# P and K u as plain float32 matmuls on parts of the TensorE array, in a graph-attention kernel

### What does this kernel compute?

```python
z_l, z_g, v = h @ W_lang.T, h @ W_grav.T, h @ W_V.T
zn = z_l / max(norm(z_l), EPS)
A_l = max(zn @ zn.T, 0) * not_eye
d2 = max(sq + sq.T - 2 * z_g @ z_g.T, 0)          # sq: row sums of z_g ** 2
A_g = exp(-d2 / (2 * sigma ** 2)) * not_eye
K_l, K_g = row_stochastic(A_l * mask), row_stochastic(A_g * mask)
K = w_l * K_l + (1 - w_l) * K_g
out = (K @ v) @ W_O.T
x = layernorm(x + out)
```

### Which lines change?

`y` and `u` are kept whole in float32, and `P` and `K u` become plain float32 matmuls: `P` with 128 x 64 weights (the transposed x itself, `xt_raw`, now in two buffers) for one graph each, with the output in one half of the PSUM partitions; `K u` with 64 x 64 weights (one graph's `K^T`) from one half of the input rows into one half of the output partitions. A ring bank is emptied by one engine, ACT or DVE in turn (`TAKER`), and not by both. The pairing of high and low x, the two additions of partial `P` and the split of `K` go away. `K u` of tiles 0 and 1, all of `P`, and `K u` of tiles 2 and 3 follow each other behind the first `u` product. The halves of a `K u` tile come out in other rows than before, so `x` for the residual and the output move in transfers of 64 partitions: four loads for one, two stores for one. The products `y` and `u` themselves stay as they were.

```diff
-    LAST_Y = USES[7]
+    TAKER = dict(zip(USES, ("act", "dve", "act", "act", "act", "dve", "act", "dve", "act", "dve", "act", "dve")))
...
-    x_t = x.rearrange("b n d -> (b n) d").rearrange("(g t p) d -> g p t d", t=T, p=P)
-    out_t = out.rearrange("b n d -> (b n) d").rearrange("(g t p) d -> g p t d", t=T, p=P)
+    x_t = x.rearrange("(g r a h) n d -> g r a n h d", r=PAIRS, a=2, h=2)
+    out_t = out.rearrange("(g r a h) n d -> g r a h n d", r=PAIRS, a=2, h=2)
...
-        xt_raw = sb("xt_raw", [P, C, GT])
+        xt_raw = [sb(f"xt_raw{i}", [P, C, GT]) for i in range(2)]
         x_res = [sb(f"x_res{i}", [P, T, D]) for i in range(2)]
         xt_hi = [sb(f"xt_hi{i}", [P, C, GT], F32R) for i in range(2)]
-        xt_pair = [sb(f"xt_pair{i}", [P, C, T, 2 * P], F32R) for i in range(2)]
-        xt_lo = [pair[:, :, :, N:N + P] for pair in xt_pair]
-        y_both = sb("y_both", [P, C, 2, 2, GT], F32R)
-        y_hi, y_lo = y_both[:, :, 0], y_both[:, :, 1]
-        u_hi = [sb(f"u_hi{i}", [P, T, D], F32R) for i in range(2)]
-        u_lo = [sb(f"u_lo{i}", [P, T, D], F32R) for i in range(2)]
-        raw = {"lang": x_res[0], "grav": x_res[1], "v": xt_raw, "o": x_in}
+        xt_lo = [sb(f"xt_lo{i}", [P, C, GT], F32R) for i in range(2)]
+        y = sb("y", [P, C, 2, GT])
+        u = [sb(f"u{i}", [P, T, D]) for i in range(2)]
+        spare = [sb(f"spare{i}", [P, C, D], F32R) for i in range(4)]
...
-        p_sb = sb("p_sb", [P, PAIRS, 2, 2, 2, N])
-        p_far = sb("p_far", [P, PAIRS, 2, 2, N])
+        wo_t_hi, wo_t_lo = spare[0], spare[1]
         p_mix = sb("p_mix", [P, PAIRS, 2, 2, N])
+        p_turned = sb("p_turned", [P, PAIRS, 2, 2 * 2 * N])
...
+            def store_tile(g, t):
+                for a in range(2):
+                    sp.dma_start(out_t[g, t // 2, a, t % 2], x_res[g % 2][a * N:(a + 1) * N, t, :]).then_inc(stored, DMA)
...
-            def mix(i, pair):
-                pool.wait_ge(p_far_ready, PAIRS * i + pair + 1)
-                for h in range(2):
-                    rows = slice(h * N, (h + 1) * N)
-                    nc.gpsimd.tensor_tensor(p_mix[rows, pair], p_sb[rows, pair, :, :, h, :], p_far[rows, pair],
-                                            ALU.add).then_inc(mix_ready, 1)
-                    pool.wait_ge(mix_ready, 2 * (PAIRS * i + pair) + h + 1)
...
-            def take_hi(i, parity, *use, winding=False):
-                dst = {"y": lambda k, c: y_hi[:, c, k, :],
-                       "u": lambda t: u_hi[parity][:, t, :]}[use[0]](*use[1:])
-                hi_of_bank(dst, bank_of(i, use, winding)[:], uses_to(i, use, winding))
-            def pair_up(i, parity, c):
-                act.wait_ge(xt_hi_done, C * i + c + 1)
-                blocks = xt_pair[parity][:, c].rearrange("p t (q n) -> p t q n", n=N)[:, :, 0:4:3, :]
-                nc.scalar.copy(blocks, xt_hi[parity][:, c, :].rearrange("p (t q n) -> p t q n", t=T, q=2)
-                               ).then_inc(xt_pair_done, 1)
+            def take(i, parity, *use, winding=False):
+                act.wait_ge(ring_ready, uses_to(i, use, winding))
+                nc.scalar.copy(place_of(parity, use), bank_of(i, use, winding)[:]).then_inc(taken["act"], 1)
...
-                nc.scalar.copy(p_sb[:, pair].rearrange("p a k h m -> p a (k h m)"), p_halves()[0]).then_inc(p_copied, 1)
-            def move_p(i, pair):
-                act.wait_ge(p_saved, PAIRS * i + pair + 1)
-                for h in range(2):
-                    rows, far = slice(h * N, (h + 1) * N), slice((1 - h) * N, (2 - h) * N)
-                    done = nc.scalar.copy(p_far[rows, pair], p_sb[far, pair, :, :, h, :])
-                done.then_inc(p_far_ready, 1)
...
-            def kernel_hi(g):
-                act.wait_ge(k_crossed, g + 1)
-                for h in range(2):
-                    rows = slice(h * N, (h + 1) * N)
-                    done = nc.scalar.copy(kt_hi[rows, :, rows], k_turned[rows, 1])
-                done.then_inc(kt_hi_done, 1)
...
-            def take_lo(i, parity, *use, winding=False):
-                hi, lo = {"y": lambda k, c: (y_hi[:, c, k, :], y_lo[:, c, k, :]),
-                          "u": lambda t: (u_hi[parity][:, t, :], u_lo[parity][:, t, :])}[use[0]](*use[1:])
-                lo_of_bank(lo, bank_of(i, use, winding)[:], hi, uses_to(i, use, winding))
-            def turn_next(g, c):
-                dve.wait_ge(xt_lo_done, C * (g - 1) + c + 1)
-                turn_squares(g, c)
-            def add_p(i, pair):
-                dve.wait_ge(p_copied, PAIRS * i + pair + 1)
-                flat_p = p_sb[:, pair].rearrange("p a k h m -> p a (k h m)")
-                nc.vector.tensor_add(flat_p, p_halves()[1], flat_p).then_inc(p_saved, 1)
+            def take(i, parity, *use, winding=False):
+                dve.wait_ge(ring_ready, uses_to(i, use, winding))
+                nc.vector.tensor_copy(place_of(parity, use), bank_of(i, use, winding)[:]).then_inc(taken["dve"], 1)
...
-            def kernel_lo(g):
-                dve.wait_ge(kt_hi_done, g + 1)
-                for h in range(2):
-                    rows = slice(h * N, (h + 1) * N)
-                    done = nc.vector.tensor_sub(kt_lo[rows, :, rows], k_turned[rows, 1], kt_hi[rows, :, rows])
-                done.then_inc(kt_lo_done, 1)
...
-            def inner_products(i, parity, t, winding=False):
-                both = xt_pair[parity]
-                a = t % 2
+            def inner_products(i, parity, t, ahead_of_last=None, finish=True, winding=False):
+                pair, a = t // 2, t % 2
+                dst = p_bank[pair][:, 0:2 * P].rearrange("p (a k m) -> p a k m", a=2, k=2)
                 if t == 0:
-                    pe.wait_ge(ring_lo, uses_to(i, LAST_Y, winding))
-                    pe.wait_ge(xt_pair_done, C * (i + 1))
-                if t == 2:
-                    pe.wait_ge(p_saved, PAIRS * i + 1)
-                for h in range(2):
-                    dst = p_bank[a].rearrange("p (s k h m) -> p s k h m", s=2, k=2, h=2)[:, :, :, h, :]
-                    tok = slice(t * P + h * N, t * P + (h + 1) * N)
-                    done = product(dst, [(both[:, c, t, h * P:(h + 1) * P], y_both[:, c, :, :, tok])
-                                         for c in range(C)])
+                    for who in ("act", "dve"):
+                        last = [use for use in USES[0:8] if TAKER[use] == who][-1]
+                        pe.wait_ge(taken[who], takes_to(i, last, winding))
+                if a == 0 and finish:
+                    pe.wait_ge(p_copied, PAIRS * (i - 1) + pair + 1)
+                for c in range(C):
+                    for h in range(2):
+                        tok = slice(t * P + h * N, t * P + (h + 1) * N)
+                        if ahead_of_last and c == C - 1 and h == 1:
+                            ahead_of_last()
+                        done = nc.tensor.matmul(dst[h * N:(h + 1) * N, a], xt_raw[parity][:, c, tok], y[:, c, :, tok],
+                                                start=c == 0, stop=c == C - 1)
                 done.then_inc(p_ready, 1)
-            def attend(g, parity, t, winding=False):
-                if t == 0:
-                    pe.wait_ge(kt_lo_done, g + 1)
+            def wait_to_attend(g, pair, winding=False):
+                if pair == 0:
+                    pe.wait_ge(k_crossed, g + 1)
                 if winding and g in O_BANKS:
-                    pe.wait_ge(ring_lo, uses_to(g, ("u", t), True))
-                    if g == A and t >= 2:
-                        pe.wait_ge(p_saved, PAIRS * (B_ + 1))
-                elif t >= 2:
-                    pe.wait_ge(o_added, T * g + t - 1)
-                product(o_bank_of(g, t, winding)[:], three(kt_hi[:, t, :], kt_lo[:, t, :], u_hi[parity][:, t, :],
-                                                           u_lo[parity][:, t, :])).then_inc(o_ready, 1)
+                    for t in (2 * pair, 2 * pair + 1):
+                        pe.wait_ge(taken[TAKER["u", t]], takes_to(g, ("u", t), True))
+                    if g == A and pair == 0:
+                        pe.wait_ge(o_added, T * A)
+                    if g == A and pair == 1:
+                        pe.wait_ge(p_copied, PAIRS * (B_ + 1))
+                elif pair == 1:
+                    pe.wait_ge(o_added, T * g + 2)
+            def attend(g, parity, pair, winding=False, waited=False):
+                if not waited:
+                    wait_to_attend(g, pair, winding)
+                for a in range(2):
+                    t = 2 * pair + a
+                    for h in range(2):
+                        rows = slice(h * N, (h + 1) * N)
+                        done = nc.tensor.matmul(o_bank_of(g, 2 * pair + h, winding)[a * N:(a + 1) * N, :],
+                                                k_turned[rows, 1, t, :], u[parity][rows, t, :], start=True, stop=True)
+                done.then_inc(o_ready, 1)
```

(201 more changed lines are left out.)

185 lines of the change are left out of this document (59 added, 126 removed).

### What did one profiled run look like?

One profiled execution on the slowest core, in us unless ns is written; L12 is line 12 of the kernel. 1 busy time (PEld: TensorE's weight loads), 2 busy tenths in 40 slices (PEclk: granted clock), 3 DMA queues, 4 the chain that ended last, 5 costly groups with the idle time before them and its releaser, 6 DMA issues.

```text
span 544.1 us, 8894 instructions
## 1 busy us (share of the span) xinstructions
PE 532.3 (98%) x2607; PEld 449.8 (83%) x2607; DVE 430.4 (79%) x1026; ACT 419.7 (77%) x943; POOL 169.8 (31%) x181
## 2 busy tenths in 40 slices
PE   8999999999999999999999999999999999999993
PEld 7978888888888888888888888888888888888881
DVE  4735788878797887878798887879788787978785
ACT  4545676878797887879788787879788787889774
POOL 1032415141422405142331514142240514333204
PEclk9999999999999999999999999999999999999998
DMA  8990708054290918357090927529091734712134
GB/s 303 147 171 2 78 0 78 1 70 164 37 197 0 169 63 112 119 54 178 13 187 31 150 81 72 160 34 197 0 162 69 114 117 55 177 59 96 40 116 155
DMA packets 152246, 54.78 MB, mean 101 GB/s; under 512 B 133796, under 2 KB 133796, under 8 KB 152228
## 3 DMA queue, kind: packets, MB, share of 16 engines
q1 hardware_dynamic: 152064, 54.54, 50.3%
q10 hardware_dynamic: 164, 0.03, 0.0%
HBM read 37.78 MB, written 16.78 MB: 100 GB/s over the span
## 4 chain that ended last, share of the span: by engine, by line
PE 89%; DVE 3%; DMA 3%; SPq 2%; ACT 1%; POOL 0%; issue 0%; ACTq 0%; DVEq 0%
PE ring L1141 68%; PE p_banks L1056 12%; PE o_bank L1056 7%; DMA x_in<-in_x_dram 2%; SPq L277 2%; PE ring L1078 1%; DVE xt_raw L743 1%; DVE y_both L694 1%; DMA x_res<-in_L_gnn_W_lang_dram 1%; DVE x_res L859 1%; PE ring L1056 0%; DVE k_sb L841 0%; POOL xt_pair L349 0%; ACT k_turned L517 0%; PE p_banks L1050 0%
## 5 line engine op out<-in xcount | busy, mean ns | idle before, releaser
L349 POOL TENSOR_TENSOR xt_pair<-xt_raw,xt_hi 128x512 fp32r<-128x512 f32 x64 | 84.2, 1318 | 249.3 <-ACT xt_hi L461 249.1
L1141 PE MATMUL ring<-xt_hi,tri_hi 128*128 128x512 f32 x320 | 124.6, 389 | 0.4 <-DVE y_both L694 0.4
L1141 PE MATMUL ring<-xt_pair,tri_hi 128*128 128x512 f32 x320 | 124.5, 389 | 0.0
L1141 PE MATMUL ring<-xt_hi,tri_lo 128*128 128x512 f32 x320 | 124.5, 389 | 0.0
L694 DVE TENSOR_TENSOR y_both<-ring,y_both 128x512 fp32r<-128x512 f32 x128 | 85.9, 684 | 19.9 <-ACT y_both L425 15.3
L1141 PE MATMUL ring<-wvo_hi,xt_hi 128*128 128x512 f32 x256 | 99.9, 390 | 0.0
L1141 PE MATMUL ring<-wvo_lo,xt_hi 128*128 128x512 f32 x256 | 99.8, 390 | 0.0
L1141 PE MATMUL ring<-wvo_hi,xt_pair 128*128 128x512 f32 x256 | 99.6, 389 | 0.0
L425 ACT CAST y_both<-ring 128x512 fp32r<-128x512 f32 x128 | 72.9, 583 | 31.7 <-PE ring L1141 28.5
L1056 PEld LDWEIGHTS p_banks<-y_both,xt_pair 128*128 128x128 f32 x512 | 67.1, 190 | 5.0 <-DVE y_both L694 1.2
L1141 PEld LDWEIGHTS ring<-xt_hi,tri_hi 128*128 128x128 f32 x320 | 60.1, 188 | 13.2 <-DVE y_both L694 0.8
(11 more groups left out here) (129 smaller groups left out, 816.4 us busy)
## 6 DMA issues: line engine op xcount, KB each, us to landing
x_in<-in_x_dram SPq DMA_DIRECT2D x64, 256.0 KB, 5.9
x_res<-in_x_dram SPq DMA_DIRECT2D x16, 1024.0 KB, 5.3
out_dram<-x_res SPq DMA_DIRECT2D x64, 256.0 KB, 3.7
x_res<-in_L_gnn_W_lang_dram SPq DMA_DIRECT2D x4, 256.0 KB, 3.5
x_in<-in_L_gnn_W_O_dram SPq DMA_DIRECT2D x4, 256.0 KB, 4.8
x_res<-in_L_gnn_W_grav_dram SPq DMA_DIRECT2D x4, 256.0 KB, 5.6
xt_raw<-in_L_gnn_W_V_dram SPq DMA_DIRECT2D x4, 256.0 KB, 6.5
mask<-in_adj_dram ACTq DMA_DIRECT2D x2, 16.0 KB, 5.7
```

What stands on the lines that cost most here:

```text
L349: nc.gpsimd.tensor_tensor(xt_lo[parity][:, c], xt_raw[:, c, :].rearrange("p (t n) -> p t n", t=T), xt_hi[parity][:, c, :].rearrange("p (t ...
L1141: done = nc.tensor.matmul(dst[:], lhs_t, rhs, start=m == 0, stop=m == len(terms) - 1)
```

### How fast was the old version?

| | before |
|---|---|
| median of 3 runs | 545.66 us (545.22 to 545.7) |
| profiled execution, own time | 545.96 us |
| its span in the trace | 544.1 us |
| PE busy | 532.3 us, 98% |
| DVE busy | 430.4 us, 79% |
| ACT busy | 419.7 us, 77% |
| POOL busy | 169.8 us, 31% |
| mean granted TensorE clock | 0.997 of full speed |

### Did it help?

Run time went down by 1.7%.

| | before | after |
|---|---|---|
| median | 545.68 us (545.22 to 546.33) | 536.12 us (535.73 to 537.74) |
| profiled execution, own time | 545.96 us | 537.74 us |
| its span | 544.1 us | 535.8 us |
| PE busy | 532.3 us | 521.9 us |
| DVE busy | 430.4 us | 332.1 us |

The ratio of the times is 0.983, 95% interval 0.9807 to 0.9852: 9.6 us or 1.7% faster. Some 98 us of DVE work and 120 us of ACT work went away; the time fell by a tenth of that.

A forecast was written before the change was run, and what follows sets the result against it. The prediction took TensorE to bound the groups: 1.0 us less in each of 16 groups, 16 us, plus 1.7 us at the end, together about 17 us, so 529 us, range 512 to 565.

The forecast's parts named there:

- relief of DVE, ACT and POOL is worth nothing in the body: In the groups' body, TensorE is busy for all 32.00 us of a window, so work DVE, ACT and POOL lose gains nothing.
- P and K u at 5.5 us a group with the changes of form included: TensorE's P and K u matmuls in each group: 5.5 us after the change, for 6.54 before.
- The forecast of 1.0 us saved a group: Cheaper P and K u on TensorE save 1.0 us in each of 16 groups, 16 us.
- its own bounds for P and K u: P and K u per group: 3.1 us at the transposition's rate per column, 6.2 at twice the time.
- The strongest way to a slower kernel, no overlap: P and K u parts not working side by side: 16.6 us a group, 10 more, 705 us; slower had chance 0.29.
- The split of K leaving the end, 1.7 us: At the kernel's end the split of K leaves the chain, from 530.93 to 532.64 us, saving 1.7 us.

### Why the direction and the range were right and the gain was taken too large

**The main cause.** The kernel is bound by TensorE, and the change makes P and K u cheaper for it: 5.69 us a group for 6.54, less 0.19 lost around them. A period, the time from one group to the next, fell from 31.09 to 30.39 us, and the twelve periods from group 1 to group 13 give 8.3 us. That is all of the difference between the two profiled executions, whose ends cancel: 3.9 us gained in the last groups, 1.9 lost at the start and 2.0 in the last stores. The medians differ by 9.6. A plain float32 matmul is dear: one of 512 columns takes 0.89 us (3.57 / 4 with all of K u on one quarter of the array), where one float32r matmul on the whole array takes 0.23. It pays only because the parts of the array (halves of its columns for P, quarters for K u) work side by side. With every matmul on the same part the same work took 2 x 3.57 + 7.13 us a group, and the kernel 674.61 us, far slower than before the change.

**That relief of DVE, ACT and POOL is worth nothing in the body: right.** DVE lost 98 us of work and ACT 120. PE was busy for all of the 32 us from 136 to 168 before and after, and the period fell by what PE's own pieces fell: 0.85 less 0.19 is 0.66, of 0.70 measured; the rest is rounding of the pieces.

**P and K u at 5.5 us a group with the changes of form included: the step that failed.** This term of the sum was mis-sized. They cost 5.69 us, and 0.19 more in the whole-array matmuls around them: 5.88. Shared out evenly over the parts, the times with everything on one part would give 7.13 / 2 + 2 x 3.57 / 4 = 5.35 us, so the forecast was near but for what is not shared out. The matmuls of K u for two tiles, a pair, took 3.57, 1.86 and 1.02 us on one, two and four parts, which is about 0.17 + 3.4 / parts, an estimate from those three. So 0.17 us of each pair is not shared out, twice a group. Going from the whole array to the parts and back, an episode, costs some 0.2 us, about half of it on each side. With the second K u pair moved behind another u product, so that a group has two episodes, a group took 0.23 us more and the kernel 539.54 us for 536.12. The forecast of 1.0 us saved a group became 0.70, in sixteen groups about 5 us less.

That the 5.5 lay so near is in part luck. It was picked between 3.1 and 6.2 us, which came from float32 transpositions at 0.13 us for 128 columns and from twice that. A product of 128 columns took 0.22 us (7.13 / 32 with P all on one half), 1.7 times a transposition. And the odds were too sure: a gain of 1.7% is close to no change at all, to which the forecast gave a chance of 0.03, though its own bounds for P and K u reached up to 6.2 us, near the 6.54 of before.

The Trainium skill, "FP8 and Floating Point Precision", section "TensorE Precision Notes", says that true float32 takes four passes. The runs agree: 0.89 us for 512 columns on one part is 3.9 times the 0.23 us of the float32r matmul. "TensorEngine Tiling (Array Packing)", section "Key Properties", says that tiles (the parts here) run in parallel and that a change of tiling mode drains the engine. The overlap was shown here; that the 0.2 us an episode is such a drain fits what the second episode cost, and fits that the second whole-array matmul behind an episode starts 0.34 us after the first, as it does behind a wait (0.33 us at the end of the kernel before). But no run shows what the engine does in it.

**The strongest way to a slower kernel, no overlap: rightly thought out, and not what happened.** It was priced at 16.6 us a group, from twice the time of the transpositions; with everything on one part it measured 14.3. With K u alone on two of the four parts a pair took 0.84 us more and the kernel 563.90 us, slower than before the change.

**The split of K leaving the end, 1.7 us: right in kind, its size not isolated.** Before, PE waited at the end 1.3 us for the low part of K and 1.1 us for the low part of u; after, it waits for neither. From group 13 on the changed kernel gained 3.9 us, of which 1.4 are two cheaper periods and 2.5 are left for the end. The 3.9 are the difference of two larger effects: TensorE was done 5.9 us earlier, counted from group 13, and the work behind its last matmul took 5.7 us instead of 3.6, since the K u of all four tiles of the last group now comes last. How much the split of K alone gave was not taken apart, and the order of work changed too.

**What the forecast left out: the transfers of 64 partitions.** They cost 2.9 us: with transfers over all 128 partitions, in wrong row order, the changed kernel took 533.24 us for 536.12. Only the ends pay. At the start the residuals of the first two groups move at 215 to 243 GB/s instead of 360 to 400, and x of group 1, behind them in the queue, lands 3.7 us later; DVE waits for it ahead of emptying a ring bank, and so TensorE waits in group 0. At the end the last stores take 5.4 us instead of 3.4. In the body the same transfers are hidden: its twelve periods take 364.72 us with either. With as many transfers as the changed kernel has, but each over all partitions, it took 534.79 us. P of group 0 then started at 50.85 us, as early as with single loads (50.90; 52.62 over 64 partitions), so at the start it is the partitions reached and not the count. The stores at the end paid for both: they took 4.1 us.

The Trainium skill, "SBUF — State Buffer", section "Door 1: The DMA port swizzle", says that partitions 0 to 63 reach 8 of 16 ports, with 196 GB/s measured for 328 over all, at 1 MiB. Rates here fall somewhat further, about 200 for 385 GB/s in the last stores.

Summed: 8.3 us in the twelve periods and 3.9 in the last groups, less 2.9 for the transfers, is 9.3, of 9.6 measured. Against the forecast of about 17 us, P and K u gave some 5 us less, the transfers took 2.9, and the end gave 0.8 more.

### What carries over to other kernels?

A plain float32 matmul on part of the array is worth it only where the other parts are at work in the same time: count the cost per part, divide by the parts that neighbouring matmuls fill in turn, and add what is not shared out. Here that was some 0.2 us for each episode that leaves the whole array, and 0.17 us more for each K u pair in it. Put all such work of a round into one episode. Where a new layout of the output shortens the reach of transfers to 64 partitions, look at the first loads and the last stores, since nothing hides those.

### What did the runs show of the hardware that was not expected?

Strict turns between the parts are worth something, but the parts overlap without them too. With the four P matmuls of one column half in a row and then the four of the other, P took 4.47 us a group, for 3.65 in turns and 7.13 with all in one half. So a matmul of the second half is begun while earlier ones of the first are still at work; how far ahead was not measured. If only the last matmul of each row of four overlapped the first of the next row, that could save at most 7 x 0.22 us of the 7.13, and 2.66 were saved.
